# Quarter loads, interleaved splits and moved operations at the end of a fused attention kernel

### What does this kernel compute?

```python
for l in (1, 2):                                   # two cross attentions, 16 heads of 128
    h = layer_norm(x) * scale + offset
    q, k, v = h @ wq + bq, ctx @ wk + bk, ctx @ wv + bv      # k and v get one more bias row
    x = x + softmax(q @ k.T / sqrt(128)) @ v @ wo + bo
h = layer_norm(x) * scale + offset
x = x + gelu(h @ w_fc1 + b_fc1) @ w_fc2 + b_fc2    # 512 -> 2048 -> 512
q, k, v = x @ Wq + bq, ctx @ Wk + bk, ctx @ Wv + bv          # 32 query heads of 16, 8 key heads
x = x + softmax(q @ k.T / 4 + mask) @ v @ Wo + bo
out = (x - mean) / sqrt(var + 1e-6) * gamma + beta # x is 112 x 512, ctx 375 x 512, for each core
```

### What does the change do?

The last six blocks (B 0 to B 3, LQ, LO) are loaded in four quarters with a semaphore each, and each quarter waits only for the old quarter's low part. LO's load waits until ScalarE has rounded all of LQ. The high part of GELU's output is made by ScalarE (Copy) in place of VectorE. On VectorE the two residual additions stand ahead of LQ's splits, one quarter of which follows each addition and each split of the transposed x; on ScalarE, LQ's fourth quarter stands between the two high parts of x. The last norm's power of -0.5, on GpSimd, becomes a square root on ScalarE and a reciprocal on VectorE.

```diff
@@ -75,6 +75,8 @@
 LAST_SLOT = {("K1", 0): 0, ("A", 0): 1, ("A", 1): 3, ("A", 2): 2, ("A", 3): 0, ("B", 0): 1, ("B", 1): 3, ("B", 2): 2, ("B", 3): 0,
              ("LQ", 0): 1, ("LO", 0): 3}
 
+PIECES = [("B", 0), ("B", 1), ("B", 2), ("B", 3), ("LQ", 0), ("LO", 0)]
+
 POOL_BLOCKS = [name for name in BLOCKS if name in (("Q", 0), ("A", 1), ("A", 2), ("LO", 0)) or name[0] == "O"
                or name[0] == "Q" and name[1] % G]
 DVE_BLOCKS = [name for name in BLOCKS if name not in POOL_BLOCKS]
@@ -149,7 +151,8 @@
 
 def loads(b):
 
-    return 16 * (b // RAW + (1 if b % RAW else 0))
+    pieces = BLOCKS[b] in PIECES
+    return 16 * sum((BLOCKS[k] in PIECES) == pieces for k in range(b, 0, -RAW))
 
 
 def build(nc, x_d, first_d, mask_d, w_d, wv_d, par_d, pick_d, rows_d, qrow_d, vrow_d, gb_d, out_d):
@@ -247,6 +250,7 @@
         first_loaded = [sem(f"first_loaded{i}") for i in range(3)]
         k0_mm, k0_out = sem("k0_mm"), sem("k0_out")
         w_loaded = [sem(f"w_loaded{i}") for i in range(RAW)]
+        piece_loaded = [[sem(f"piece_loaded{i}_{c}") for c in range(C)] for i in range(RAW)]
         vbias_loaded, wv_loaded, pick_loaded, mask_loaded, gb_loaded = (
             sem(n) for n in ("vbias_loaded", "wv_loaded", "pick_loaded", "mask_loaded", "gb_loaded"))
         v_row = sem("v_row")
@@ -328,9 +332,16 @@
                     if b == BLOCK[BODY_BLOCKS[w][0]] + RAW:
                         load_query_row(w + 1)
 
-                if b > RAW:
-                    wait_low(sp, BLOCKS[b - RAW])
-                sp.dma_start(w_raw[:, b % RAW, :], w_d[b - 1]).then_inc(w_loaded[b % RAW], 16)
+                if BLOCKS[b] in PIECES:
+                    for c in range(C):
+                        cols = slice(c * D, (c + 1) * D)
+                        if b > RAW:
+                            wait_low(sp, BLOCKS[b - RAW], c)
+                        sp.dma_start(w_raw[:, b % RAW, cols], w_d[b - 1][:, cols]).then_inc(piece_loaded[b % RAW][c], 16)
+                else:
+                    if b > RAW:
+                        wait_low(sp, BLOCKS[b - RAW])
+                    sp.dma_start(w_raw[:, b % RAW, :], w_d[b - 1]).then_inc(w_loaded[b % RAW], 16)
 
             load(1)
             load_query_row(0)
@@ -345,8 +356,10 @@
             sp.dma_start(wv_raw, wv_d).then_inc(wv_loaded, 16)
             sp.dma_start(pick_raw, pick_d).then_inc(pick_loaded, 16)
             sp.dma_start(mask_sb[:, :], mask_d).then_inc(mask_loaded, 16)
-            for b in range(RAW + 4, len(BLOCKS)):
+            for b in range(RAW + 4, len(BLOCKS) - 1):
                 load(b)
+            sp.wait_ge(w_hi, 4 * BLOCK["LQ", 0] + 4)
+            load(len(BLOCKS) - 1)
 
             sp.wait_ge(bo_add, 2)
             sp.dma_start(gb, gb_d.partition_broadcast(S)).then_inc(gb_loaded, 16)
@@ -458,9 +471,9 @@
             add_bias_row(3)
 
             b = BLOCK["LO", 0]
-            pool.wait_ge(w_loaded[b % RAW], loads(b))
             pool.wait_ge(fc2_mm, 2)
             for c in range(4):
+                pool.wait_ge(piece_loaded[b % RAW][c], loads(b))
                 hi, _, full = weight_parts(("LO", 0), c)
                 pool.tensor_copy(hi, full).then_inc(last_hi, 1)
             for c in range(4):
@@ -471,15 +484,17 @@
                 js = slice(2 * jp, 2 * jp + 2)
                 pool.wait_ge(z1_inv, jp + 1)
                 pool.tensor_copy(rz_wide[:, js, :, :], zsum1[:, js, :].unsqueeze(3).broadcast_to([S, 2, KV, HS])).then_inc(z_wide, 1)
-            inverse_root(3)
 
 
         @block.scalar
         def _(act):
             def split(b, c):
                 name = BLOCKS[b]
+                if name in PIECES:
+                    act.wait_ge(piece_loaded[b % RAW][c], loads(b))
+                elif b and c == 0:
+                    act.wait_ge(w_loaded[b % RAW], loads(b))
                 if b and c == 0:
-                    act.wait_ge(w_loaded[b % RAW], loads(b))
                     if release(name):
                         s, count = release(name)
                         act.wait_ge(by_name[s], count)
@@ -675,6 +690,11 @@
                 for f in range(HG):
                     act.activation(g32[m % 2][:, f, :], (t_ps, o_ps)[m % 2][:, f * S:(f + 1) * S], ACT.Gelu,
                                    bias=par[:, P_FC1 + HG * m + f:P_FC1 + HG * m + f + 1]).then_inc(gelu_done, 1)
+
+            def gelu_hi(m):
+                act.wait_ge(gelu_done, HG * (m + 1))
+                after(act, fc2_mm, m - 1)
+                act.activation(g_s[:, m % 2, 0], g32[m % 2][:, :, :], ACT.Copy).then_inc(g_hi, 1)
 
 
             for c in range(C):
@@ -731,21 +751,27 @@
             keys1_hi(3)
             split_all(("A", 3))
             gelus(0)
+            gelu_hi(0)
             split_all(("B", 0))
             gelus(1)
+            gelu_hi(1)
             split_all(("B", 1))
             gelus(2)
+            gelu_hi(2)
             split_all(("B", 2))
             gelus(3)
+            gelu_hi(3)
             split_all(("B", 3))
             load_table(1, ACT.Exp)
-            split_all(("LQ", 0))
+            split_all(("LQ", 0), range(0, 3))
 
 
             for half in range(2):
                 act.wait_ge(ht_mm, 4 + half)
                 act.activation(hb_s[:, 0, 2 * half:2 * half + 2, :], q1_ps[half][:, 0:2 * S].rearrange("p (c q) -> p c q", c=2),
                                ACT.Copy).then_inc(hb_hi, 1)
+                if half == 0:
+                    split_all(("LQ", 0), range(3, 4))
             def queries1_hi(half):
                 act.wait_ge(qt_mm, GROUPS + half + 1)
                 act.activation(qT_s[:, 0, 2 * half:2 * half + 2, :], q1_ps[half][:, 0:2 * S].rearrange("p (j q) -> p j q", j=2),
@@ -809,6 +835,9 @@
             sums1_out(1)
             heads1_hi(1)
             heads1_hi(2)
+            load_table(0, ACT.Sqrt)
+            act.wait_ge(ln_step, LN_STEPS * 3 + 3)
+            act.activation(rstd[:, 1:2], rstd[:, 0:1], ACT.Sqrt).then_inc(root, 1)
             act.wait_ge(fin, 3)
             act.dma_start(out_d[:, D // 2:D], x_sb[:, D // 2:D]).then_inc(out_stored, 16)
 
@@ -1579,10 +1608,7 @@
                 after(dve, gt_mm, m - 1)
                 dve.tensor_copy(f_sb[:, m % 2, :], proj[NUMBER["F", m, 0] % 3][0:S, :]).then_inc(proj_out, 1)
 
-            def gelu_parts(m):
-                after(dve, fc2_mm, m - 1)
-                dve.wait_ge(gelu_done, HG * (m + 1))
-                dve.tensor_copy(g_s[:, m % 2, 0], g32[m % 2][:, :, :]).then_inc(g_hi, 1)
+            def gelu_lo(m):
                 low(g_s[:, m % 2, 0], g_s[:, m % 2, 1], g32[m % 2][:, :, :], g_hi, m + 1, g_lo)
 
 
@@ -1654,17 +1680,16 @@
             fc1_out(1)
             split_all(("A", 3))
             fc1_out(2)
-            gelu_parts(0)
+            gelu_lo(0)
             split_all(("B", 0), range(0, 2))
             fc1_out(3)
             split_all(("B", 0), range(2, 4))
-            gelu_parts(1)
+            gelu_lo(1)
             split_all(("B", 1))
-            gelu_parts(2)
+            gelu_lo(2)
             split_all(("B", 2))
-            gelu_parts(3)
+            gelu_lo(3)
             split_all(("B", 3))
-            split_all(("LQ", 0))
             for half in range(2):
                 cols = slice(half * D // 2, (half + 1) * D // 2)
                 dve.wait_ge(fc2_mm, MG + half)
@@ -1672,12 +1697,14 @@
                     dve.wait_ge(bo_add, 3)
                     dve.wait_ge(y_add, GROUPS)
                 dve.tensor_tensor(x_sb[:, cols], x_sb[:, cols], f2_ps[half][0:S, 0:D // 2], ALU.add).then_inc(y_add, 1)
+                split_all(("LQ", 0), range(half, half + 1))
 
 
             for half in range(2):
                 cs = slice(2 * half, 2 * half + 2)
                 low(hb_s[:, 0, cs, :], hb_s[:, 1, cs, :], (t_ps, y_ps)[half][:, 0:2 * S].rearrange("p (c q) -> p c q", c=2),
                     hb_hi, 2 * (LAYERS + 1) + half + 1, hb_lo)
+                split_all(("LQ", 0), range(half + 2, half + 3))
             n = NUMBER["Q1", 0, 0]
             dve.wait_ge(q_row_loaded, 16 * (GROUPS + 1))
             def queries1_out(half):
@@ -1792,6 +1819,9 @@
             dve.tensor_scalar(rstd[:, 0:1], mv[:, 1:2], EPS1, None, ALU.add).then_inc(ln_step, 1)
             dve.wait_ge(gb_loaded, 16)
             dve.scalar_tensor_tensor(x_sb[:, :], x_sb[:, :], mv[:, 0:1], gb[:, 0, :], ALU.subtract, ALU.mult).then_inc(fin, 1)
+            dve.wait_ge(root, 4)
+            dve.reciprocal(rstd[:, 1:2], rstd[:, 1:2]).then_inc(z1_inv, 1)
+            dve.wait_ge(z1_inv, 3)
             inverse_deviation(3)
             dve.wait_ge(fin, 1)
             for half in range(2):
```

### What does the profiler show before the change?

The page is one execution under the profiler, slowest core; times in us unless marked ns, Lnnn a source line. Parts: engine busy times, 40 slices in busy tenths (PEclk is TensorE's granted clock), DMA queues, the critical chain, the costliest instruction groups (busy, mean ns, idle before and its releaser), DMA issues.

```text
span 328.7 us, 5386 instructions; the slowest of 8 cores (324.8 to 328.7 us)
## 1 busy us (share of the span) xinstructions
PE 306.7 (93%) x1830; PEld 267.3 (81%) x1830; DVE 241.7 (74%) x531; ACT 210.5 (64%) x490; POOL 131.4 (40%) x146
## 2 busy tenths in 40 slices
PE   3997899999999999999999999999999999899981
PEld 3875898899899889879988998998888788776751
DVE  2575778868586857888678685778778699489955
ACT  4375677757457757537667675477777578179950
POOL 0248636365086044216524640870446900640001
PEclk9999799999999999999999999999999999799997
DMA  7997664463433573433553634336533579200000
GB/s 200 305 295 228 223 162 143 144 246 138 157 130 129 191 223 106 152 128 132 155 178 119 243 129 158 133 135 230 172 130 129 165 263 309 88 2 0 2 3 28
DMA packets 9130, 50.94 MB, mean 155 GB/s; under 512 B 1256, under 2 KB 1720, under 8 KB 3616
## 3 DMA queue, kind: packets, MB, share of 16 engines
q1 hardware_dynamic: 8720, 50.45, 46.5%
q10 hardware_dynamic: 128, 0.11, 0.1%
q0 software_dynamic: 256, 0.03, 0.1%
HBM read 50.33 MB, written 0.23 MB: 154 GB/s over the span
## 4 chain that ended last, share of the span: by engine, by line
PE 71%; DVE 14%; DMA 6%; issue 5%; ACT 2%; POOL 1%; SPq 1%; POOLq 0%; DVEq 0%; ACTq 0%
PE bank L827 44%; PE bank L862 9%; DMA w_raw<-in_w 6%; PE bank L866 5%; DVE w_split L1331 4%; PE bank L924 4%; DVE p_all L1707 3%; PE bank L906 3%; PE bank L926 2%; DVE w_raw L1714 1%; PE bank L1161 1%; PE bank L886 1%; POOL w_split L405 1%; DVE kT_s L1563 1%; DVE ctx_raw L1580 1%
## 5 line engine op out<-in xcount | busy, mean ns | idle before, releaser
L405 POOL TENSOR_TENSOR w_split<-w_raw,w_split 128x512 fp32r<-128x512 f32 x68 | 88.7, 1331 | 41.8 <-ACT w_split L487 22.9
L487 ACT ACTIVATE w_split<-w_raw 128x512 fp32r<-128x512 f32 x164 | 90.8, 626 | 7.2 <-DMA w_raw<-in_w 7.0
L827 PE MATMUL bank<-ctx_s,w_split 128*128 128x376 f32 x384 | 74.5, 340 | 0.9 <-DVE w_split L1331 0.9
L827 PE MATMUL bank<-w_split,ctx_s 128*128 128x512 f32 (+1 forms) x288 | 71.4, 396 | 1.3 <-DVE w_split L1331 1.3
L827 PEld LDWEIGHTS bank<-ctx_s,w_split 128*128 128x128 f32 x384 | 66.0, 190 | 1.9 <-DVE w_split L1331 1.2
L1331 DVE TENSOR_TENSOR w_split<-w_raw,w_split 128x512 fp32r<-128x512 f32 x96 | 65.1, 722 | 2.5 <-ACT w_split L487 2.5
L827 PEld LDWEIGHTS bank<-w_split,ctx_s 128*128 128x128 f32 (+1 forms) x288 | 52.5, 186 | 13.5 <-DVE w_split L1331 2.0
L396 POOL DMA_DIRECT2D v_s<-vbias_s x8 | 4.6, 569 | 73.1 <-DVE v_s L1331 73.1
L508 ACT ACTIVATE p_all<-bank,nmax 112x376 f32<-112x376 f32 x32 | 18.2, 571 | 17.7 <-DVE nmax L1352 17.7
L862 PE MATMUL bank<-w_split,hb_s 128*112 128x512 f32 x96 | 27.5, 403 | 0.7 <-POOL w_split L405 0.6
L1352 DVE TENSOR_REDUCE nmax<-bank 112x1 f32<-112x376 f32 x32 | 17.0, 545 | 14.2 <-PE bank L827 14.2
(11 more groups left out here) (140 smaller groups left out, 517.4 us busy)
## 6 DMA issues: line engine op xcount, KB each, us to landing
w_raw<-in_w SPq DMA_DIRECT2D x42, 1024.0 KB, 6.2
q_row<-in_qrow SPq DMA_DIRECT2D x9, 224.0 KB, 7.1
bo<-in_rows SPq DMA_DIRECT2D x1, 896.0 KB, 20.4
p_all<-in_first SPq DMA_DIRECT2D x2, 443.5 KB, 4.6
p_all<-in_first SPq DMA_DIRECT2D x1, 887.0 KB, 8.7
bo<-in_gb SPq DMA_DIRECT2D x1, 448.0 KB, 8.4
p_all<-in_pick SPq DMA_DIRECT2D x1, 264.0 KB, 6.5
p_all<-in_wv SPq DMA_DIRECT2D x1, 256.0 KB, 5.7
```

The lines of the kernel that those rows point to most:

```text
L405: pool.tensor_tensor(lo, full, f32(hi), ALU.subtract).then_inc(w_lo_pool, 1)
L487: act.activation(hi, full, ACT.Copy).then_inc(w_hi, 1)
L827: mm = pe.matmul(out, l(a), r(b), start=(i == 0 and k == 0), stop=(i == len(pairs) - 1 and k == len(PASSES) - 1))
```

### What were the times without the change?

| | |
|---|---|
| time, median of 3 runs | 331.13 us (330.92 to 331.33) |
| the profiled execution's own time | 330.51 us |
| its span, slowest core (5) | 328.7 us |
| spans of the eight cores | 324.8 to 328.7 us |
| PE / DVE / ACT / POOL busy | 93% / 74% / 64% / 40% of the span |
| chain that ended last, by engine | PE 71%, DVE 14%, DMA 6%, issue 5%, ACT 2% |
| last weight blocks, issue to landing | 6.2 us (median) for 1024 KB |

### What did the forecast say?

Behind the body's last layer norm TensorE is not always busy and the path passes between engines. First transpose 2.7, clock 0.4, last norm 0.2: 3.3 us from 331.13 gives 327.8 us, range 326.5 to 329.4.

### What happened to the run time?

The kernel now needs 1.1% less time.

| | before | changed |
|---|---|---|
| time, beside each other | 331.23 us | 327.56 and 327.89 us |
| ratio | | 0.9889 (0.9848 to 0.9931) |
| the same again, in a later run | | 327.94 us, 0.9874 (0.9825 to 0.9923) |
| span of the profiled execution, slowest core | 328.7 us | 326.1 us |

The change makes the kernel 1.1 to 1.3% faster: 331.23 - 327.73 = 3.5 us between the medians. (Executions in which the cores of one die showed a much lower granted clock are left out everywhere: for the changed kernel two of the first four, at 361 and 363 us.)

A forecast was written before the change was run, and what follows sets the result against it.

The forecast's parts named there:

- 2.7 us had been forecast: At the last attention's start: first transpose of x near 278.5 us instead of 281.22, 2.7 us earlier.
- The casts on VectorE pace the last splits; their move brings 1.2 us: Last fc2 block: moving four 0.39 us GELU casts to ScalarE ends the last split and product 1.2 us earlier.
- The residual no longer waits for the query splits: Behind fc2: first residual half runs under the product's second half, second starts at once; first transpose near 278.5 us.
- Quarter loads remove ScalarE's waits: Last weight blocks: quarter loads remove ScalarE's waits for whole blocks, so it can take GELU's casts; no size given.
- I count nothing lost around the interleaved query splits: Query projection: weights split in gaps around the residual and its splits, last quarter ready near 281.6 us; loss nothing.
- 0.7 us gained if the clock no longer falls, for half the chance: Query projection, granted clock 0.55 before: 0.7 us gained if it no longer falls, half the chance, 0.4 in the sum.
- The forecast's own window: Profile rows the prediction cited for the query projection behind the first transposes, with a granted clock of only 0.55.
- the fourth split, which the forecast had ready in time: Query projection: last quarter of query weights ready near 281.6 us, when TensorE wants its fourth slice.
- 0.2 us at the last norm: Last norm: GpSimd's 0.99 us root gives way to ScalarE's 0.20 us operation plus a reciprocal; only 0.2 us won.
- the forecast for the slower side: Quarter loads and held last load land late, delaying the query projection over 3 us: about 332 us; slower chance 0.03.

### Why was the prediction right, and where it was wrong?

The main cause of the 3.5 us is that the first transpose of x, with which the last attention begins, starts earlier. Counted from the last fc1 transposes it came after 9.64 us instead of 12.64 on the slowest core: 3.00 of the 3.37 us found between the slowest cores. 2.7 us had been forecast. Two parts of the change bring it. With GELU's casts gone from VectorE the second MLP product ends 9.8 us after those transposes instead of 11.1, on every core. And with VectorE's residual additions ahead of its splits of the query weights, the transpose follows the product directly, where TensorE had idled 0.73 to 1.77 us.

- "The casts on VectorE pace the last splits; their move brings 1.2 us": right. With the casts put back alone the kernel took 329.84 us, 0.9938 of before, and the transpose came 1.3 us later on every core.
- "The residual no longer waits for the query splits": right. With the splits put back ahead of it the stretch grew from 9.65 to 11.55 us on most cores and the time was 329.09 us.
- "Quarter loads remove ScalarE's waits": right in kind, small and uneven. With whole loads alone the stretch was unchanged on six cores, 0.45 and 0.6 us longer on two.
- "I count nothing lost around the interleaved query splits": this step failed. In the changed kernel the third of these splits takes 1.75 us, 0.68 elsewhere, and TensorE idles 0.95 us. With GpSimd's 1.28 us bias addition kept out of its way, and nothing else changed, it takes 0.68 us and the query transpose comes 1.06 us earlier. Both VectorE's split and GpSimd's addition read two arrays of SBUF. VectorE's work that has one of its two inputs in PSUM was not drawn out: the addition of the query bias took 0.42 us beside that same GpSimd addition, and in the kernel before beside GpSimd's copies and subtractions. The Trainium skill, "SBUF — State Buffer", section "SBUF: two separate sides", says that VectorE with two SBUF inputs and a GpSimd instruction that reads SBUF share a pair of ports as an exclusive lock, which the one that starts first keeps for the whole instruction. The trace agrees: the split, begun 0.09 us after the addition, ended 0.56 us after it.
- "0.7 us gained if the clock no longer falls, for half the chance", 0.4 us in the sum: mis-sized. The stretch from the first transpose of x to the query transpose took 3.93 us at full clock and 5.35 to 5.44 us on cores where the granted clock fell, so 1.5 us was at stake. The forecast's own window said as much: 3.70 us at a clock of 0.55 leave up to 1.7 us to gain. Before, the clock fell on four of eight cores, the slowest among them, and in the two traces of the changed kernel on none. But the stretch now takes 5.33 us at full clock, 1.40 us longer than 3.93. 1.06 us of that is the overlap with GpSimd's addition. The other 0.34 us stays when the overlap is taken away, and the runs don't divide it; in it TensorE waits 0.21 us for the fourth split, which the forecast had ready in time. So the slowest core won 0.10 us here and the four cores that had kept their clock lost 1.40 us.
- "0.2 us at the last norm": 0.34 us measured there, 0.27 us on the stretch that holds it.
- The agreement of the total is in part luck. Measured between the slowest cores it is 3.00 + 0.10 + 0.27 = 3.37 us against 2.7 + 0.4 + 0.2 = 3.3: the clock's gain, more than three times the 0.4 us counted, and the loss at the interleaved splits, counted as nothing, nearly cancelled each other.
- What the forecast for the slower side named as a danger, the late load of the output weights, is what protects the change. With only the order of residual and splits changed the kernel was 1.6% slower, 336.1 to 337.9 us: on three cores GpSimd ran its addition and eight operations on the output weights back to back and VectorE's split took 8.85 us. With the late load added to that it was 0.35% faster (330.22 us), with all splits at 1.75 us. Without it, the otherwise full change took 328.5 to 331.1 us, 0.9933 of before, which is 0.4 to 0.6% more than with it; two further executions of it, at 334 and 336 us with one core far behind the others, are not in this figure. Nor did the late load delay what follows: from the query transpose to the output scaling it was 38.51 to 38.55 us with it and 38.54 to 38.94 without. The 332 us named for this danger was also more than its "over 3 us" gives: 327.8 + 3 = 330.8.

The parts don't add up: the order alone loses, the order with the late load gains 0.35%, and everything without the order gains 0.7%; the whole gains 1.1 to 1.3%. The same shows in the time to the first transpose: 11.80 to 12.85 us before, 11.54 to 12.51 with everything but the order, 10.9 with everything but the move of GELU's cast, 9.65 with both. Without the new order the product did end earlier, 9.8 us after the last fc1 transposes on seven cores, but TensorE then idled 1.74 to 2.16 us, because the query splits still stood ahead of the residual. So the order pays in either case, and the move of the casts pays its 1.3 us only once the order is there.

### What carries over to other kernels?

Where work of VectorE with two SBUF inputs is moved onto the critical path, look at what GpSimd does in those microseconds, and price the overlap at GpSimd's whole run of back-to-back instructions, not at one. Withholding GpSimd's input for a few microseconds, or one wait ahead of its addition (1.06 us won here on every core), can be worth more than an early start. And compare stretches between the same instructions on all cores: here that showed 9.64 to 9.66 us where the spans varied by 2.5 us from core to core.

### What did the runs show of the hardware?

- VectorE can be kept out for a whole sequence: with only the order changed, one 0.68 us split lasted 8.85 us while nine GpSimd instructions ran for 8.39 us in a row, on three cores. On the five other cores, with the same program, the split lasted 1.74 to 1.76 us, and GpSimd's four copies took 2.75 to 3.23 us in place of 2.28. Which of the two goes first after an instruction is not fixed by the program's order; what decides it stayed open.
- The idle time in front did not decide the clock by itself: in the kernel before, core 7 idled 1.65 us ahead of the first transpose of x and kept a clock of 1.00 (3.93 us for the stretch), while core 5 idled 1.57 us and was granted 0.55 (5.43 us). With everything changed but the order, the eight cores idled 1.74 to 2.16 us there, and the clock fell on one of them, after 1.74 us. Core 7 of the kernel before, the transpose of x and the window in which the query projection runs:

```profile
280.84 0.41 PE L1147 MATMUL bank<-ident,x_sb 112*128 112x112 f32 x2 [1.65 <-DVE x_sb L1674]
```

```profile
282.50:284.80 2.30, 2.30 (x22) 2.20 (x20) 0.82 (x2) 0.00 (x0) 2.30 (x4) 1.00 0.03 7
```
